# Order of scores, side products and products with the values on TensorE in an attention kernel

### What is the reference?

```python
def attention(x):                      # x is layernorm(input)
    q, k, v = x @ Wq, x @ Wk, x @ Wv
    latent = (k + v) @ W_down_kv       # 32 columns
    kh, vh = heads(latent @ W_up_k), heads(latent @ W_up_v)
    scores = clip(einsum('bhqd,bhkd->bhqk', heads(q), kh) * scale, -1e4, 1e4)
    decay = exp(-0.01 * 0.01 * abs(i - j))
    attn = softmax(clip(scores * decay, -1e4, 1e4), axis=-1)
    return unheads(einsum('bhqk,bhkd->bhqd', attn, vh)) @ Wo

x = x + attention(layernorm(x))
x = x + fp8_product(layernorm(x), kernel) + bias      # rounded to float8_e4m3 before the product
```

### What does the change do?

In a quad whose scores are to be fixed (the first eight quads excepted, which run in float32), TensorE issues the scores of both slots before the products with the values of the quad two back; before, these products stood between the two slots. A side product of such a quad, which stood behind the second slot's scores, now stands between the two slots. In other quads the order stays. The table of side products moves some of them: the rows and the product of the feed-forward part of even units from quads 30 and 34 to 34 and 36 of the count from the unit's start, the second k projection and the first q projection made in the first batch's time from quads 28 and 30 to 30 and 34, and that q projection in later batches' time from 28 to 30.

```diff
--- before.py
+++ after.py
@@ -111,6 +111,7 @@
 
 
 
+
 FIRST_VALUES = 1
 JOBS = [(FIRST_VALUES, "v", 0), (3, "v", 1), (10, "q", 1), (22, "n", 0)]
 
@@ -121,16 +122,16 @@
 
 
 
-TAIL_ROWS = [28 if not is_shared(_u) else 34 if _u % 2 else 30 for _u in range(UNITS)]
-TAIL_PRODUCTS = [30 if not is_shared(_u) else 36 if _u % 2 else 34 for _u in range(UNITS)]
+TAIL_ROWS = [34 if is_shared(_u) else 28 for _u in range(UNITS)]
+TAIL_PRODUCTS = [36 if is_shared(_u) else 30 for _u in range(UNITS)]
 
 for _u in range(1, UNITS):
     JOBS += [(_u * UNIT_QUADS + _q, _k, _u - 1) for _q, _k in (
         (10, "sp"), (14, "proj"), (TAIL_ROWS[_u], "xqT"), (TAIL_PRODUCTS[_u], "y"))]
 for _b in range(B - 1):
     JOBS += [(_b * STREAM + _q, _k, 2 * (_b + 1) + _h) for _q, _k, _h in (
-        (6 if _b else 14, "T", 0), (18, "T", 1), (22 if _b else 26, "k", 0), (26 if _b else 28, "k", 1),
-        (28 if _b else 30, "q", 0), (38, "q", 1), (50, "v", 0), (54, "v", 1))]
+        (6 if _b else 14, "T", 0), (18, "T", 1), (22 if _b else 26, "k", 0), (26 if _b else 30, "k", 1),
+        (30 if _b else 34, "q", 0), (38, "q", 1), (50, "v", 0), (54, "v", 1))]
     JOBS += [(_b * STREAM + 60, "n", _b + 1)]
 JOBS += [(3 * STREAM + 18, "flags", 0), (3 * STREAM + 20, "flag", 0)]
 
@@ -975,6 +976,7 @@
                 unit, g, kc = place_of(quad)
                 b, qh = divmod(unit, 2)
                 in_f32 = quad < F32_GROUPS * NB
+                both_first = not in_f32 and variant(quad)[1] is not None
                 if in_f32:
                     pe.wait_ge(q0_ready, 1 + variant(quad)[0])
 
@@ -995,9 +997,13 @@
 
                         pe.wait_ge(exp_done, 2 * quad - 1)
                     qk(s)
-                    if quad >= 2 and s % 2 == in_f32:
+
+
+                    if s % 2 == 0 and quad in PE_SIDE and both_first:
+                        job(*PE_SIDE[quad])
+                    if quad >= 2 and s % 2 == (in_f32 or both_first):
                         weigh(quad - 2)
-                if quad in PE_SIDE:
+                if quad in PE_SIDE and not both_first:
                     if quad == FIRST_VALUES:
                         pe.wait_ge(v_ones, 1)
 

```

### What does the profiler show before the change?

How to read it: one execution, slowest core, us unless ns; L and a number is a source line. 1 busy time by engine, 2 the same in 40 slices (tenths; PEclk the granted TensorE clock), 3 DMA queues, 4 the chain that set the end, 5 groups by cost and what they waited for, 6 DMA issues and landing times.

```text
span 523.8 us, 9403 instructions
## 1 busy us (share of the span) xinstructions
PE 486.4 (93%) x3452; PEld 111.6 (21%) x3452; DVE 277.5 (53%) x646; ACT 490.0 (94%) x535; POOL 219.2 (42%) x285
## 2 busy tenths in 40 slices
PE   8899999999999999999999999999999999999961
PEld 3311211122122212122121212122121212121220
DVE  6515554555654564546645564554654564445646
ACT  4789999999999999999999999999999999999961
POOL 0989429790720249971450229992101121002110
PEclk9999999999999999999999999999999999999995
DMA  6689889947994104567966002747977000100000
GB/s 178 200 244 222 312 201 219 335 181 167 248 211 106 29 7 162 203 243 158 256 161 139 8 5 76 272 167 203 262 159 183 8 4 7 48 0 2 1 21 24
DMA packets 50483, 73.79 MB, mean 141 GB/s; under 512 B 6208, under 2 KB 29184, under 8 KB 50432
## 3 DMA queue, kind: packets, MB, share of 16 engines
q1 hardware_dynamic: 49344, 72.72, 50.6%
q10 hardware_dynamic: 1088, 0.41, 0.3%
HBM read 35.40 MB, written 35.65 MB: 136 GB/s over the span
## 4 chain that ended last, share of the span: by engine, by line
PE 56%; ACT 29%; issue 7%; DVE 7%; DVEq 0%; ACTq 0%
ACT probs L770 29%; PE ps L970 27%; PE ps L954 16%; DVE ps L1206 3%; PE ps L834 2%; PE ps L950 2%; PE ps L839 1%; PE ps L867 1%; PE ps L830 1%; PE ps L862 1%; PE ps L809 1%; PE ps L824 0%; PE ps L874 0%; DVE xn L1254 0%; PE ps L880 0%
## 5 line engine op out<-in xcount | busy, mean ns | idle before, releaser
L770 ACT ACTIVATE probs<-ps 128x1024 f32<-128x1024 f32 x512 | 478.9, 1061 | 9.5 <-DVE ps L1206 5.9
L970 PE MATMUL ps<-probs,V 128*9 128x512 f32 x2048 | 267.8, 594 | 3.2 <-ACT probs L770 0.8
L1206 DVE TENSOR_TENSOR ps<-ps,consts 128x256 f32<-128x256 f32 (+1 forms) x256 | 144.3, 566 | 173.3 <-PE ps L954 166.0
L954 PE MATMUL ps<-Qs,Ks 64*128 64x512 bf16 x992 | 179.0, 385 | 13.6 <-ACT probs L770 6.9
L954 PEld LDWEIGHTS ps<-Qs,Ks 64*128 64x128 bf16 x992 | 42.7, 93 | 281.0 <-ACT probs L770 266.5
L970 PEld LDWEIGHTS ps<-probs,V 128*9 128x9 f32 x2048 | 31.3, 88 | 80.5 <-issue 59.8
L572 POOL TENSOR_SCALAR rs<-mv 128x4 f32<-128x4 f32 (+1 forms) x10 | 2.3, 231 | 102.7 <-DVEq L1388 102.2
L1214 DVE COPY pv_out<-ps 105x512 f32<-105x512 f32 x31 | 21.4, 692 | 34.4 <-PE ps L970 34.4
L655 POOL TENSOR_TENSOR xs<-xs,magic 128x512 f32<-128x512 f32 x7 | 8.9, 1278 | 70.3 <-DVE magic L1267 70.3
L606 POOL TENSOR_TENSOR sq<-sq,parts 128x1024 f32<-128x1024 f32 (+1 forms) x16 | 28.4, 1773 | 1.3
L608 POOL TENSOR_TENSOR parts<-sq,parts 128x1024 bf16<-128x1024 f32 (+1 forms) x16 | 28.3, 1771 | 1.3
(11 more groups left out here) (148 smaller groups left out, 280.9 us busy)
## 6 DMA issues: line engine op xcount, KB each, us to landing
Qs<-qp_dram SPq DMA_DIRECT2D x26, 512.0 KB, 8.7
qp_dram<-parts SPq DMA_DIRECT2D x14, 768.0 KB, 5.2
Ks<-kp_dram SPq DMA_DIRECT2D x26, 384.0 KB, 5.7
kp_dram<-parts SPq DMA_DIRECT2D x12, 384.0 KB, 3.4
kp_dram<-parts SPq DMA_DIRECT2D x6, 768.0 KB, 4.4
qp_dram<-parts SPq DMA_DIRECT2D x7, 512.0 KB, 6.3
Qs<-qp_dram SPq DMA_DIRECT2D x10, 256.0 KB, 9.4
X<-L_attn_x SPq DMA_DIRECT2D x9, 256.0 KB, 3.1
```

What stands on the lines that cost most here:

```text
L770: nc.scalar.activation(probs[:, quad % RING, 2 * jp:2 * jp + 2, :].rearrange("p j n -> p (j n)"), ps_all[:, bank * CH:(bank + 2) * CH], AC ...
L954: last = nc.tensor.matmul(bank, Ks[half, g, jp, key_cols(v, kc)], Qs[half, g, jp, qh, v, :], start=True, stop=True)
L970: last = nc.tensor.matmul(pv[32 * j:32 * j + VW, :], V[:, unit // 2 * NB + kc, HG * j + g, :], probs[:, quad % RING, j, :], start=i == 0, ...
L1206: nc.vector.tensor_tensor(own, own, factors, ALU.mult).then_inc(fixed, 1)
```

### What were the times without the change?

| | |
|---|---|
| time, median of 3 | 525.74 us |
| the profiled execution | 525.57 us, span 523.8 us |
| TensorE (PE) busy | 486.4 us, 93% |
| ScalarE (ACT) busy | 490.0 us, 94% |
| VectorE (DVE) busy | 277.5 us, 53% |
| GpSimd (POOL) busy | 219.2 us, 42% |
| mean granted TensorE clock | 0.989 of full speed |

### What was expected?

ScalarE was taken to bound the kernel, its exponentials busy 478.9 of 523.8 us; 525.7 us less 3.1 (2.9 of late-score waits, 0.2 at the start) gave 522.6 us, range 521.2 to 525.3.

### What happened to the run time?

Change in run time: -0.41%.

| | before | changed |
|---|---|---|
| time, median of 14 runs | 525.75 us (525.45 to 527.17) | 524.14 us (521.85 to 525.63) |
| ratio | | 0.9959, 95% interval 0.9945 to 0.9973 |
| the profiled execution | 525.57 us, span 523.8 us | 525.42 us, span 523.6 us |
| ScalarE busy in exponentials (page) | 478.9 us | 473.7 us |
| ScalarE idle before exponentials (page) | 9.5 us | 13.5 us |

The profiled execution is one of its slower ones.

A forecast was written before the change was run, and what follows sets the result against it.

The forecast's parts named there:

- The mechanism of the saving: In quads to be fixed, 0.98 us of products with the values delays the second scores; reordered, the exponential starts on its beat.
- The size of the saving: 2.9 of the 3.3 us of ScalarE's waits between 60 and 500 us taken back, plus 0.2 us at the start.
- 12 exponentials in 11.54 us: Inside the attention loop ScalarE's exponentials run back to back, 0.96 us each.
- The exponential at 316.87 us: In the chain after the k product at 311.84, it starts after 0.21 us of idleness; reordered, at 316.66.
- a quad of 1.92 us: ScalarE's time for one quad in the attention loop, against TensorE's 1.6 us for products and scores together.
- three to four quads: Time TensorE needs in attention to make up a side product, which adds 1.1 us to its 1.6 us a quad.
- The rival's mechanism: TensorE idles about 0.6 us between a fixed quad's scores; some 55 side products lose 0.06 us or more: about 529 us; slower 0.08.
- The spacing of the side products: Spacing of four quads protects waits with two large side products close together; no separate size given.

### Why was the prediction right on the direction and the time, and wrong on two of its sizes?

The forecast was 522.6 us in a range of 521.2 to 525.3; 524.14 us was measured. That the time fell into the range was luck, as two errors worked against each other: about 9 us were saved, not 3.1, and 7.4 us were given back by a stall that the forecast did not have.

**The mechanism of the saving was right.** The forecast said that in a quad to be fixed the second slot's scores were late only because the products with the values stood ahead of them, and that ScalarE would be back on its beat. In the trace of the changed kernel both slots' scores and both fixes run in one row, and the fifteen waits of ScalarE for a fix from 60 to 500 us, 3.3 us in total, are gone. The median step from one exponential to the next is 0.90 us in both kernels. The mean step to the odd slot of every other quad, over quads 32 to 254, fell from 0.994 to 0.935 us (0.925 with the stall removed by the two edits described below), while with the stall removed the three other steps moved by 0.01 us or less.

**The size of the saving was wrong by three times.** The forecast read "12 exponentials in 11.54 us" as ScalarE's own beat of 0.96 us, and counted as loss only the idle time that the page shows. In the kernel before an exponential in front of a late one lasts mostly 1.02 us, but ScalarE starts the next one 0.904 us after it where its input is ready. So a start that is up to about 0.12 us late leaves no idle time, and a later one shows about 0.12 us less than it costs. The exponential at 316.87 us that the forecast read is an example: the one before it started at 315.64, its beat was 316.54 and not 316.66, so it was 0.33 us late, and the profile shows 0.21. The 0.96 us already held such late starts (and the whole length of the last of the twelve): in the kernel before, 121 of the steps after the eighth quad are over 0.93 us, in the changed kernel 76. From 60 to 500 us the parts of the steps beyond 0.904 us sum to 18.3 us in the kernel before and to 9.9 us with the change and the stall removed, 8.4 us less, where the idle time fell by 3.3 us only. To remove the stall, VectorE takes the sums of a finished unit one quad later, and the 1 MB of stores of k and q goes out behind the loads; so the changed kernel takes 516.70 us for 525.68 us of the kernel before in the same session: 9.0 us less. The same two edits in the kernel before made it 2.8 us slower (528.51 us), so the saving isn't theirs. The same misread beat gave the forecast a quad of 1.92 us, and three to four quads to make up a side product of 1.1 us; by 1.81 us a quad and TensorE's 1.6 us it is about five, an estimate. The Trainium skill, "ScalarE: Activation LUTs", section "What ACT_TABLE_LOAD costs", says the same of the kind: an ACTIVATE with immediate scale and bias takes 186 ns + 0.833 ns per element, an estimate of 1,039 ns for 1,024 elements, and neighbours overlap by about 93 ns. The trace agrees on the duration (median 1,042 ns in the kernel before), and has a larger overlap, 1,024 - 904 = 120 ns in front of a late exponential; the measurement decides.

**The stall was not in the forecast.** It is the main cause of the small outcome: VectorE stood 6.9 us at quad 71 (0.4 us in the kernel before) for the sums of the finished unit, which small transfers of 16 KB were still bringing, with the fixes of quad 72 behind it. ScalarE stood 5.6 us, TensorE 4.9 us, and TensorE then ran at half clock for 6.8 us. Moving only VectorE's instruction behind the next quad brought the time to 518.43 us; that and another order of the transfers brought 516.70 us, so the stall cost 7.4 us of the median. Of the 6.5 us by which VectorE's wait grew in the profiled executions, 3.7 us are from asking sooner (at 150.7 us for 154.3) and 2.8 us from sums that came later (157.6 us for 154.8). Each part of the change feeds one of them:

- The table moves the k and q projections that are made for the second batch in the first batch's time by 2 and 4 quads. The second batch's loads are made from them, and go out later. With the table alone the loads went out 4.4 us later than before, VectorE asked for the sums at 154.1 us, nearly as before, and had them at 160.1 for 154.8, and the kernel took 532.57 us, 6.7 us more than before.
- The order makes attention faster, which asks for the sums earlier: quad 64 starts at 138.9 us for 142.0. The DMA engines were already 94% busy from 120 to 160 us of the kernel before, and its sums were 0.4 us late. The last small transfer, issued at 147.25 us, was under way for 10.2 us, in the kernel before for 5.5. With the order alone VectorE asked at 151.4 us and had the sums at 154.0, a wait of 2.6 us in the fastest of ten runs; these spread from 519.64 to 524.54 us, with a median of 523.15, so the table is not the whole of it.

That a backlog was ahead of the transfer is shown by the kernel with 1 MB of stores moved behind the loads: the same bytes, the sums 2.7 us sooner, 521.49 us. The Trainium skill, "DMA: Bandwidth & Descriptors", section "Queues, rings and completion order", says that on each DMA engine descriptors are consumed in ring order. By that rule the transfer stood behind loads issued before it. The trace agrees so far: the last load issued before the changed kernel's gather is put down as landed at 155.21 us, and the sums were there at 157.5. But a load issued behind the gather, at 147.99 us, is put down as landed at 155.08, so the landings alone don't show the order; the run with the moved stores does show the backlog. Why the changed kernel's times spread by 3.8 us from run to run was not settled. The clock record moves with the time, so a stall of varying length is likely, but only one execution of each kernel was traced. One of 13 runs of the kernel before, beside the experiments, took 530.76 us, also untraced.

**The rival's mechanism, a pause of TensorE between the two slots, was there and cost nothing that shows.** The forecast feared that TensorE, standing still until an exponential frees the second bank, would make the kernel slower. TensorE's waits for exponentials from 60 to 500 us rose from 6.1 to 15.8 us, 4.9 of it in the stall, and to 10.6 us with the stall removed. There ScalarE waited 0.2 us for scores.

**The spacing of the side products** was forecast only as help to the order. With the order new it is worth 1.6 us: 0.8 us from quad 0 to 64 (125.68 us with the old table, 124.87 with the new) and 0.8 us from quad 88 to 255 (309.46 and 308.62 us). With the order old it is worth 0.4 us. These are single executions. Against that stands its part of the stall: by the medians the changed kernel is 1.0 us slower than with the order alone (524.14 for 523.15 us), which is not clear of the spread.

### What carries over to other kernels?

Take an engine's beat from the starts of neighbouring instructions where nothing delays them, not from busy time over count: idle time hides every delay shorter than the overlap of two neighbours, and here hid two thirds of the saving. Before an engine that sets the pace is made faster, look at every wait that is already at its limit (here 0.4 us for a transfer under a DMA load of 94%), and at what stands behind it in the same engine's line. When work is moved for one engine's sake, follow what is made from it to its loads: two to four quads were free for TensorE and cost 6.7 us by way of the queue.

### What did the runs show of the hardware that was not expected?

- Exponentials of 128x1024 from PSUM last 1,042 ns (median of the kernel before) and start every 904 ns where nothing delays them.
- A 16 KB move from one on-chip tile to another took 10.2 us from issue to landing behind staged loads, at some 225 GB/s, and 5.5 us in the kernel before.
- In the changed kernel TensorE stood from 155.50 to 160.36 us; its granted clock was 0.50, 1.2 for 2.4 GHz, from 159.93 us for 6.8 us, and eight 512-column matmuls took 1.90 us for 1.05. With the table alone TensorE stood 4.9 us from 157.97, and the clock was at half from 159.80; with only the stores moved it stood 2.2 us from 155.51, and the clock was at half from 158.21, for 6.8 us in both. With only the sums taken a quad later it stood 1.9 us, with the order alone 0.6 us, and the clock stayed at full. With the table alone it had stood 1.8 us when the clock fell, so the length of the pause alone does not tell the cases apart.
